# A recommender kernel: one embedding table held turned in SBUF and read a column at a time by VectorE

### What does this kernel compute?

```python
N_CAT, VOCAB, D = (26, 6250, 128)
B, DENSE_NUM = (2048, 13)
...
h = jax.nn.relu(dense @ W0 + b0)
h = jax.nn.relu(h @ W1 + b1)
b_mlp_out = h @ W2 + b2
emb = jax.vmap(lambda tbl, idx: tbl[idx])(emb_tables, emb_indices)
sparse = jnp.transpose(emb, (1, 0, 2))
T = jnp.concatenate([b_mlp_out[:, None, :], sparse], axis=1)
Z = jnp.einsum('bnd,bmd->bnm', T, T)
row, col = jnp.triu_indices(N, k=1)
Z_flat = Z[:, row, col]
combined = jnp.concatenate([b_mlp_out, Z_flat], axis=1)
return combined @ Wp + bp
```

### What was edited?

GpSimd gathers 24 tables (23 in every second tile) and no longer table 24. At the start table 24 is loaded whole into memory that later is `vecT`, TensorE transposes its 50 cuts, and VectorE and ScalarE copy them into `columns`, which has the 128 elements of a row on the partitions and the 6250 rows side by side. In the loop VectorE copies one column per sample from `columns` into `vecT`: 32 offsets are loaded into registers, then 32 copies of 128x1 follow, and this four times per tile, behind the first four groups. The gram of a tile waits for the last of these copies. The local indices of tables 23, 24 and 25 are computed with the samples on the partitions and spread by small TensorE products with the identity; ScalarE evicts them, where before VectorE worked on a copy of table 25's indices that was loaded to all partitions. The last group of transposes has one table as before, the group ahead of it three instead of four.

```diff
     ROW_BYTES = 4 * D
-    PICKED = TABLES - 1
-    BY_ROW = PICKED - 2
-    PIECES = [(0, 2), (2, 13), (13, PICKED)]
+    BY_COLUMN, BY_PRODUCT = TABLES - 2, TABLES - 1
+    GATHERED = TABLES - 2
+    BY_ROW = GATHERED - 2
+    LOCAL = TABLES - BY_ROW
+    PIECES = [(0, 2), (2, 13), (13, TABLES)]
+    COPY_STEPS = 4
+    ACT_ROWS = 0
+    DVE_ROWS = 32
+    assert COPY_STEPS * (ACT_ROWS + DVE_ROWS) == P
     CUT = 125
     CUTS = VOCAB // CUT
     SET = 5
@@ -61,6 +67,8 @@
     assert CUT * CUTS == VOCAB and SET * SETS == CUTS and SETS % RING == 0
     CUT_LOADS = 5
     LOADED = CUTS // CUT_LOADS
+    FIRST_LOADS = -(-AHEAD * SET // LOADED)
...
     def group_tables(k):
-        return range(k * GROUP, min(PICKED, (k + 1) * GROUP))
+        return range(k * GROUP, min(GATHERED - 1, (k + 1) * GROUP)) if k < GROUPS - 1 else range(GATHERED - 1, GATHERED)
+
+    def group_of(n):
+        return n // GROUP if n < GATHERED - 1 else GROUPS - 1
+
+    def first_of(k):
+        return group_tables(k)[0]
...
+        column_idx = sb("column_idx", [1, STEPS, SLOTS, P], i32)
+        columns = sb("columns", [P, VOCAB])
+        column_parts = columns[:, :].rearrange("d (p c) -> d c p", c=CUTS)
...
+        vecT_all = sb("vecT", [P, SLOTS, P, N])
+        vecT = [vecT_all[:, s, :, :] for s in range(SLOTS)]
+        stage = vecT_all[:, :, :, :].rearrange("p s b n -> p (s b n)")[0:CUT, 0:CUTS * D]\
+            .rearrange("p (c d) -> p c d", d=D)
...
+            for k in range(FIRST_LOADS):
+                load(hot_table, BY_PRODUCT, k, table_loaded)
+            for k in range(CUT_LOADS):
+                load(stage, BY_COLUMN, k, stage_loaded)
+            for k in range(FIRST_LOADS, CUT_LOADS):
+                load(hot_table, BY_PRODUCT, k, table_loaded)
...
+            def spread_hot(h, dst):
+                for t in range(4 * h, 4 * h + 4):
+                    mm = pe.matmul(dst[:, (t % 4) * P:(t % 4 + 1) * P],
+                                   local[:, BY_PRODUCT - BY_ROW, t:t + 1].to_broadcast([P, P]), ident[:, :],
+                                   start=True, stop=True)
+                mm.then_inc(idx_turned, 1)
+
+            def turn_idx(n, tiles, dst):
+                for k, t in enumerate(tiles):
+                    mm = pe.matmul(dst[0:1, k * P:(k + 1) * P], local[:, n - BY_ROW, t:t + 1], ident[:, :],
+                                   start=True, stop=True)
+                mm.then_inc(idx_turned, 1)
+
             pe.wait_ge(dense_loaded, 16)
-
-            for t in range(TILES):
-                if t % 4 == 0 and t >= 8:
-                    pe.wait_ge(denseT_copied, t // 4 - 1)
-                mm = pe.matmul(dense_ps[(t // 4) % 2][0:FEATURES, (t % 4) * P:(t % 4 + 1) * P],
-                               dense_sb[:, t, :], ident[:, :], start=True, stop=True)
-                if t % 4 == 3:
-                    mm.then_inc(denseT_done, 1)
+            turn_dense(0)
+            turn_dense(1)
...
+            pe.wait_ge(local_ready, 1)
+            spread_hot(0, idx_ps[0])
+            turn_idx(BY_ROW, range(1, TILES // 2, 2), idx_ps[1])
+            turn_idx(BY_ROW, range(TILES // 2 + 1, TILES, 2), idx_ps[2])
+            for h in (2, 3):
+                pe.wait_ge(denseT_copied, h - 1)
+                turn_dense(h)
+            for h in (1, 2, 3):
+                spread_hot(h, idx_ps[2 + h])
+            for h in range(4):
+                pe.wait_ge(idx_copied, h + 1)
+                turn_idx(BY_COLUMN, range(4 * h, 4 * h + 4), idx_ps[h])
...
+            for c in range(CUTS):
+                g, place = c // GROUP, c % GROUP
+                if c % LOADED == 0:
+                    pe.wait_ge(stage_loaded[c // LOADED], 32)
+                if place == 0 and g >= 2:
+                    pe.wait_ge((columns_dve, columns_act)[g % 2], g // 2)
+                mm = pe.transpose(flat_ps[g % 2][:, place * CUT:(place + 1) * CUT], stage[:, c, :],
+                                  ident[0:CUT, 0:CUT])
+                if place == GROUP - 1 or c == CUTS - 1:
+                    mm.then_inc(stage_turned, 1)
             pe.wait_ge(mlp_loaded, MLP_LOADS * 16)
+            pe.wait_ge(columns_dve, (TURNS + 1) // 2)
+            pe.wait_ge(columns_act, TURNS // 2)
...
+                    if DVE_ROWS:
+                        pe.wait_ge(picked_dve, SLOTS * i + s + 1)
...
+            def copy_hot(h, turn):
+                act.wait_ge(idx_turned, turn + 1)
+                act.activation(hot_row[:, 2 * h:2 * h + 2, :, :].rearrange("q i s p -> q (i s p)"), idx_ps[turn],
+                               ACT.Copy).then_inc(idx_copied, 1)
...
+            for h in range(2):
+                act.wait_ge(idx_turned, h + 2)
+                act.activation(near_start[:, h * STEPS // 2:(h + 1) * STEPS // 2, :].rearrange("a i p -> a (i p)"),
+                               idx_ps[1 + h][0:1, :], ACT.Copy,
+                               bias=float(BY_ROW * VOCAB * ROW_BYTES), scale=float(ROW_BYTES)).then_inc(idx_copied, 1)
...
+            for h in range(4):
+                act.wait_ge(idx_turned, h + 7)
+                act.activation(column_idx[:, 2 * h:2 * h + 2, :, :].rearrange("a i s p -> a (i s p)"),
+                               idx_ps[h][0:1, :], ACT.Copy).then_inc(idx_copied, 1)
...
+            for g in range(1, TURNS, 2):
+                act.wait_ge(stage_turned, g + 1)
+                c, m = GROUP * g, min(GROUP, CUTS - GROUP * g)
+                act.activation(column_parts[:, c:c + m, :], flat_ps[1][:, 0:m * CUT].rearrange("d (c p) -> d c p", p=CUT),
+                               ACT.Copy).then_inc(columns_act, 1)
...
-            dve.wait_ge(hot_loaded, 16)
+            dve.wait_ge(idx_copied, 1)
             dve.wait_ge(cut_ready, 1)
-            raw = hot_raw[:, :].rearrange("q (p i s) -> q i s p", i=STEPS, s=SLOTS)
-            dve.memset(hot_row[:, STEPS, :, :], 0.0).then_inc(hot_step, 1)
-            for k, (a, b) in enumerate(((0, 1), (1, 4), (4, STEPS))):
-                part = hot_row[:, a:b, :, :]
-                under = scratch[:, 0:(b - a) * SLOTS * P].rearrange("q (i s p) -> q i s p", s=SLOTS, p=P)
-                dve.tensor_scalar(part, raw[:, a:b, :, :], last_row, floor, ALU.min, ALU.max).then_inc(hot_step, 1)
-                dve.wait_ge(hot_step, 3 * k + 2)
-                dve.tensor_scalar(under, part, zero, wrap, ALU.is_lt, ALU.mult).then_inc(hot_step, 1)
-                dve.wait_ge(hot_step, 3 * k + 3)
-                dve.tensor_tensor(part, part, under, ALU.add).then_inc(hot_step, 1)
-                dve.wait_ge(hot_step, 3 * k + 4)
-                if k == 0:
-                    for q in range(RING):
-                        hot_set(0, q)
-
-            for q in range(RING, AHEAD + RING):
+            for q in range(AHEAD + RING):
                 hot_set(0, q)
+            for g in range(0, TURNS, 2):
+                dve.wait_ge(stage_turned, g + 1)
+                c, m = GROUP * g, min(GROUP, CUTS - GROUP * g)
+                dve.tensor_copy(column_parts[:, c:c + m, :], flat_ps[0][:, 0:m * CUT].rearrange("d (c p) -> d c p", p=CUT))\
+                    .then_inc(columns_dve, 1)
+            dve.wait_ge(idx_copied, 10)
             dve.memset(gram_ps[:, :, :], 0.0).then_inc(gram_zeroed, 1)
+            dve.wait_ge(columns_dve, (TURNS + 1) // 2)
+            dve.wait_ge(columns_act, TURNS // 2)
+            dve.wait_ge(one_ready, 1)
+            dve.wait_ge(hot_zeroed, 1)
...
+                        if DVE_ROWS and k < COPY_STEPS:
+                            first = COPY_STEPS * ACT_ROWS + k * DVE_ROWS
+                            _, picks = nc.values_load_multi_w_load_instructions(
+                                column_idx[:, bass.ds(i, 1), s, first:first + DVE_ROWS].rearrange("a b p -> a (b p)"),
+                                engines=[mybir.EngineType.DVE], min_val=0, max_val=VOCAB - 1,
+                                skip_runtime_bounds_check_because="clamped to the table's rows by this engine")
+                            for p, pick in enumerate(picks):
+                                made = dve.tensor_scalar(vecT[s][:, first + p, 1 + BY_COLUMN:2 + BY_COLUMN],
+                                                         columns[:, bass.ds(pick, 1)], one[:, :], None, ALU.mult)
+                            if k == COPY_STEPS - 1:
+                                made.then_inc(picked_dve, 1)
```

More of the change, by code:

```diff
@@ L93, in recommender_kernel @@
         ident = sb("ident", [P, P])
[L94 to L102, removed]
+        raw_idx = sb("raw_idx", [P, TABLES, TILES], i32)
+        clamped = sb("clamped", [P, TABLES, TILES])
+        table_i = sb("table_i", [P, GATHERED], i32)
+        table = sb("table", [P, GATHERED])
+        table_plus = sb("table_plus", [P, GATHERED, TILES])
+        row_idx = sb("row_idx", [P, GATHERED, TILES], i32)
+        below = sb("below", [P, LOCAL, TILES])
+        local = sb("local", [P, LOCAL, TILES])
+        one = sb("one", [P, 1])
```

(89 more changed lines are left out.)

38 lines of the change are left out of this document (28 added, 10 removed).

### Where does the old version spend its time?

The page is one execution under the profiler, slowest core; times in us unless marked ns, Lnnn a source line. Parts: engine busy times, 40 slices in busy tenths (PEclk is TensorE's granted clock), DMA queues, the critical chain, the costliest instruction groups (busy, mean ns, idle before and its releaser), DMA issues.

```text
span 510.6 us, 16008 instructions
## 1 busy us (share of the span) xinstructions
PE 439.0 (86%) x5778; PEld 327.1 (64%) x5778; DVE 234.7 (46%) x587; ACT 123.2 (24%) x230; POOL 374.0 (73%) x400
## 2 busy tenths in 40 slices
PE   4579793798989999998989896998789987799966
PEld 2467672477766767686757775686566856567644
DVE  6976252353444526353545343453525525354234
ACT  3002230123322313223312331223213222123221
POOL 6777777777777777777777777777777777777760
PEclk9799997999999999999999999999989999999989
DMA  9984333343434343433334343333433334343330
GB/s 209 247 160 63 53 78 53 56 75 54 75 52 74 54 64 65 73 53 54 73 54 74 54 75 52 75 54 52 74 57 72 54 53 73 54 74 54 74 52 21
DMA packets 23325, 36.83 MB, mean 72 GB/s; under 512 B 11824, under 2 KB 13744, under 8 KB 23183
## 3 DMA queue, kind: packets, MB, share of 16 engines
q0 software_dynamic: 12544, 25.72, 33.7%
q1 hardware_dynamic: 5492, 4.84, 4.2%
q10 hardware_dynamic: 5276, 6.13, 3.8%
HBM read 32.45 MB, written 4.19 MB: 72 GB/s over the span
## 4 chain that ended last, share of the span: by engine, by line
POOL 73%; issue 23%; PE 2%; DMA 1%; POOLq 0%; ACT 0%; DVE 0%; DVEq 0%
POOL rows L256 73%; DMA rows<-in_L_rec_emb_tables_dram,row_idx 1%; PE out_ps L355 1%; PE gram_ps L337 0%; DMA raw_idx<-in_r_emb_indices_dram 0%; PE hot_ps L282 0%; POOLq L80 0%; PE out_ps L342 0%; PE trans_ps L325 0%; ACT out_sb L453 0%; ACT vecT L425 0%; PE pair_ps L350 0%; PE gram_ps L350 0%; DVE row_idx L481 0%; DVE table_plus L477 0%
## 5 line engine op out<-in xcount | busy, mean ns | idle before, releaser
L256 POOL DMA_INDIRECT rows<-in_L_rec_emb_tables_dram,row_idx x392 | 373.1, 952 | 121.3 <-issue 119.2
L282 PE MATMUL hot_ps<-hot,hot_table 125*128 125x256 f32 x850 | 216.6, 394 | 9.1 <-DVE hot L510 9.0
L282 PEld LDWEIGHTS hot_ps<-hot,hot_table 125*128 125x128 f32 x850 | 158.0, 196 | 49.0 <-issue 27.1
L510 DVE TENSOR_SCALAR hot<-hot_row,cut_row 125x256 f32 (+1 forms) x435 | 134.3, 374 | 28.0 <-PE hot_ps L282 27.1
L543 DVE COPY vecT<-trans_ps 128x512 f32<-128x512 f32 (+1 forms) x56 | 59.5, 1062 | 132.8 <-PE trans_ps L325 132.8
L425 ACT ACTIVATE vecT<-trans_ps 128x512 f32<-128x512 f32 (+1 forms) x56 | 60.5, 1079 | 127.5 <-PE trans_ps L325 127.5
L325 PE MATMUL trans_ps<-ident,rows 128*128 128x128 f32 x400 | 64.2, 278 | 23.1 <-DMA rows<-in_L_rec_emb_tables_dram,row_idx 15.4
L337 PE MATMUL gram_ps<-vecT 128*27 128x27 f32 x4096 | 59.5, 194 | 24.0 <-ACT vecT L412 7.6
L325 PEld LDWEIGHTS trans_ps<-ident,rows 128*128 128x128 f32 x400 | 50.2, 142 | 37.8 <-issue 18.4
L337 PEld LDWEIGHTS gram_ps<-vecT 128*27 128x27 f32 x4096 | 48.4, 104 | 38.8 <-issue 21.5
L559 DVE STREAM_TRANSPOSE prod<-gram_ps 128x864 f32<-128x864 f32 x16 | 17.3, 1083 | 74.3 <-PE gram_ps L337 74.3
(11 more groups left out here) (46 smaller groups left out, 113.4 us busy)
## 6 DMA issues: line engine op xcount, KB each, us to landing
rows<-in_L_rec_emb_tables_dram SPq DMA_DIRECT2D x1024, 0.5 KB
rows<-in_L_rec_emb_tables_dram,row_idx POOLq DMA_INDIRECT x392, 2.5
out_dram<-out_sb ACTq DMA_DIRECT2D x16, 256.0 KB, 3.1
hot_table<-in_L_rec_emb_tables_dram SPq DMA_DIRECT2D x5, 560.0 KB
hot_raw<-in_r_emb_indices_dram ACTq DMA_DIRECT2D x1, 1024.0 KB, 9.0
w_sb<-in_L_rec_W_dram ACTq DMA_DIRECT2D x1, 512.0 KB
wp_pair<-in_L_rec_Wp_dram SPq DMA_DIRECT2D x14, 26.0 KB
hot_table<-in_L_rec_emb_tables_dram SPq DMA_DIRECT2D x5, 65.0 KB
```

What stands on the lines that cost most here:

```text
L256: pool.indirect_dma_start(out=rows[s][:, n, :], out_offset=None, in_=table_rows, in_offset=bass.IndirectOffsetOnAxis(ap=row_idx[:, n, t:t ...
L282: mm = pe.matmul(hot_ps[:, 0:SLOTS * P], hot_table[:, c, :], hot[0:CUT, c % (RING * SET), :], start=(c == 0), stop=(c == CUTS - 1))
L510: made = dve.tensor_scalar(hot[0:CUT, (q % RING) * SET + k, :], hot_row[0:CUT, bass.ds(i, 1), :, :].rearrange("q i s p -> q (i s p)"), cut ...
```

### How long did it take before?

| | before |
|---|---|
| time, median of 3 runs | 513.68 us (512.51 to 514.08) |
| the profiled execution's own time | 512.45 us |
| its span | 510.6 us |
| PE busy | 439.0 us (86%), 5778 instructions |
| PEld busy | 327.1 us (64%) |
| DVE busy | 234.7 us (46%), 587 instructions |
| ACT busy | 123.2 us (24%) |
| POOL busy | 374.0 us (73%), 400 instructions |
| chain that ended last | POOL 73%, issue 23%, PE 2%, DMA 1% |
| HBM | 32.45 MB read, 4.19 MB written |

### What happened to the run time?

Change in run time: +38.6%.

The changed kernel takes 711.98 us (median of 4 runs, 707.61 to 713.91) against 513.38 us of the kernel before (median of 4 runs, 512.51 to 514.08), a ratio of 1.386 with a 95% interval of 1.378 to 1.393: it is 39% slower. The profiled execution has a span of 708.0 us, the one before 510.6 us.

The account below looks back on a forecast made before the run. VectorE's in-order copies, not GpSimd's gathers, were taken to bound the loop: 25 us fixed plus 128 x 0.12 us is 40.4 us per tile, sixteen are 646 us, with a start of about 45 us near 690 us; range 540 to 860 us.

Parts of the forecast that it names:

- GpSimd would stop setting the pace: In the loop: GpSimd's 376 gathers need only 29.6 us per tile, so a copy may cost 0.036 us; 0.12 us was taken.
- If GpSimd stayed the bound: Strongest way to end faster: copies under 0.04 us fill VectorE's idle time, giving 498 us; faster by over 0.3% had 0.15.
- The copies cannot overlap the gram and come on top of a fixed part: VectorE works in order and waits for the same tile's gram, so 128 copies add to 25 us per tile.
- fixed part: Per tile: 5.3 us gram wait, 9.0 us turning to first eviction, four evictions of 1.17, four hot sets of 1.5; 25 us.
- What a copy costs: On VectorE, per single-column copy: estimated about 0.18 us, taken as 0.12 us because some should be cheaper and overlap.
- bare operation: On VectorE, a 128x1 operation without a register: 0.12/3 = 0.04 us.
- register part: Sync-queue row with loaded offset, 0.42 us, against a plain small transfer, 0.28 us: some 0.14 us for the register.
- The sum: Per tile in the loop: 25 + 128 x 0.12 = 40.4 us; sixteen tiles are 646 us.
- The start: Ahead of the loop: about 45 us, first eviction before at 38.7 us, as 3.2 MB more are loaded and turned.

### Why the prediction held, and which of its terms did not

The main cause of the measured 711.98 us (before 513.38 us) is that 128 single-column copies with their register loads hold VectorE 20.1 us per tile, in a loop through VectorE and TensorE that could not take them in. With each 32 of them made one copy from a constant place, and everything else of the change kept, the kernel took 502.8 us. The 207 us of span between the two split as follows, in the order in which parts were put back:

| VectorE per burst of 32 | span | added |
|---|---|---|
| one copy of 128x32, constant place | 501.0 us | |
| 32 plain copies of 128x1, constant places | 537.3 us | 36.3 us |
| the same as products with a column of ones | 621.6 us | 84.3 us |
| and registers, 32 loaded and their addresses worked out once per tile | 657.1 us | 35.5 us |
| loads for each burst and an address for each copy, the changed kernel | 708.0 us | 50.9 us |

The shares hang on this order, since two limits overlap: with the column of ones alone taken from the changed kernel, its copies made plain ones, it took 700.1 us.

- **GpSimd would stop setting the pace.** Forecast, and so it was: GpSimd (POOL) is gone from the chain that ended last, and 171.9 us of its idle time wait for TensorE. If GpSimd stayed the bound, 498 us was forecast; with the bursts reduced to one copy, where GpSimd waited for TensorE only 12.2 us, the kernel took 502.8 us.
- **The copies cannot overlap the gram and come on top of a fixed part.** The mechanism held: beside the copies VectorE still stands idle for 3.6 to 5.3 us ahead of a turning, waiting for the gram, and the period grew. The prediction's fixed part, 25 us per tile, was too large. Measured it is the period less VectorE's time on the copies: 40.9 - 20.1 = 20.8 us in the changed kernel, and about 20 to 21 us too with products from constant places (35.4 - 15.7), one load per tile (37.6 - 17.6) and plain copies with registers (40.3 - 19.4). (With plain copies from constant places it is 30.2 - 8.0 = 22.2 us, but there VectorE no longer decides most.) The 25 us took the 9.0 us between a turning and the next eviction as fixed for both tiles of a step. In every second tile VectorE has no eviction there, and the copies fill that idle time: they begin 6.0 us behind the turning, of which 2.1 us are a register load. That is 5.1 of the 8.4 us that a step of two tiles was set too high; in the same tile the wait for the gram was 3.6 instead of 5.3 us, and VectorE had three evictions, one of them of 0.92 us, where four of 1.17 us were counted.
- **What a copy costs.** The prediction took 0.12 us with loads and all; it was 0.157 us, of which 0.125 are the copy's busy time and 0.032 idle time ahead of bursts. It had this from a bare operation and a register part, less something for overlap, and both were off. The bare 128x1 operation was read from a memset, which reads nothing, as 0.04 us; a copy takes 0.062 us, and the product with a column of ones 0.123 us. The register part was taken from the sync queue as 0.42 - 0.28 = 0.14 us, which compares two kinds of transfer: the transfer of a single row itself has a median of 225 ns in the trace. The trace of before had the load itself, on the sync queue, at 2.04 us for 32 registers, 0.064 us per register; on VectorE it is 2.10 us, and half of that was hidden behind other work. The address, 46 ns, had no term of its own; it hides behind the product, for a copy in a burst took 0.124 us with an address each, 0.122 us with a quarter of the addresses and 0.123 us with none.
- **The sum.** 25 + 15.4 = 40.4 us per tile was forecast, 20.8 + 20.1 = 40.9 us was measured, so that two terms that were mis-sized, one too high and one too low by 4 to 5 us, cancelled. That the sum came within 0.5 us per tile is luck. The range of 540 to 860 us was wide enough for either alone.
- **The start.** About 45 us to the first eviction was forecast, for the extra loading and turning of a table; it came at 49.65 us, before at 38.66 us. The first tile has its own copies, and so its turning comes 21.9 us later than before.

This is the row of the kernel before from which the price of a register could have been read, of the line at which the sync queue loads its offsets:

```profile
L232 SPq TENSOR_LOAD <-near_start x32: 2031/2040/2544, 34.5 to 475.0; - x32
```

The Trainium skill, page "VectorE: DVE Perf Modes", section "The TRN2 errata — SBUF-src ops pay a fixed extra latency per instruction", gives 58 cycles at 0.96 GHz, plus the elements per partition divided by the speed-up of the mode, for a VectorE operation from SBUF to SBUF and speaks of a gap that many small tiles pay one by one. By that, 128x1 would take an estimated 61 ns; the plain copy from a constant place agrees, at 1.98/32 = 0.062 us. The product with a column of ones does not, at 0.123 us, and there the measurement decides. The Trainium skill, page "Vector Engine (DVE) Microarchitecture Reference", section "Instruction fetch and dispatch (NX sequencer)", says that every VectorE instruction goes through the sequencer's full dispatch. No run here shows the dispatch itself; what the traces show is that a plain copy goes from 0.062 to 0.116 us when registers and the 46 ns of an address come in.

### What carries over to other kernels?

A gather of single columns by an in-order engine was priced here per instruction, not per byte (one more copy of 32 columns added 0.14 us, one of a single column 0.124 us): ahead of such a change, multiply the number of instructions with what one costs with its address and its share of the register load, and set the product against the slack of the loop that the engine closes, not against its idle share. VectorE was idle for 54% of the kernel before, yet of 20.1 us per tile only some 7 us found room, 27.8 us of period less the fixed 20.8, and the other 13 us lengthened the period to 40.9 us. The sequencer's own rows (loads of registers, address work) stand in the trace beside the engine's, and a line that already does the same on another queue has the price.

### What did the runs show of the hardware that was not expected?

- The operand read per partition doubled a tiny VectorE instruction: 32 products of 128x1 with it take 3.93 us, 32 plain copies 1.98 us, with the same addresses. Whether a product with a constant in the instruction is as cheap as the plain copy was not tried.
- A load of 32 registers from SBUF takes 2.04 us on the sync queue and 2.10 us on VectorE's, some 65 ns per register, and overlaps what the engine still has to do.
- GpSimd's gathers had a mean of 1028 ns in the kernel with products from constant places, against 952 to 956 ns before, in the changed kernel and with plain copies. It was also longer with registers loaded once per tile (987 ns) and with the one-hot sets moved ahead (981 ns). The median stayed at 944 to 947 ns in all of them, so part of the gathers took longer, up to 2.2 us. The cause was not sought; GpSimd did not set the pace there.

```profile
L288 POOL DMA_INDIRECT rows<-in_L_rec_emb_tables_dram,row_idx x376 | 386.5, 1028 | 184.4 <-issue 110.2
```
